# A cross-attention and tree-FFN kernel: GpSimd's second norm, the turn of the probabilities and the exponentials get other slots

## The edit

1. GpSimd: `norm_x(3)` and `add_output_bias(2)` leave the steps of group 0 and stand behind `take_leaves(1)` at its end; `add_output_bias(3)` stands at the end of group 1.
2. TensorE: in groups 0 to 2 `turn_probs` goes behind the last unit product of the next group that stands at the group's end, and `attend` into step 0 of the next group, behind `hidden_units` of its step 4. The last group keeps its order.
3. ScalarE: `take_probs` follows into step 0 of the next group, behind `relu_hi` of step 4. The four exponentials of the lags and those of the softmax are split, two in one slot and two in the next. `take_lag_weights` and `take_x2` stand ahead of `take_output` where both are in one slot.
4. VectorE: `attention_out` goes to steps 1 and 2 of the next group (from the group's end and step 0); `lag_sum` goes from step 2 to step 0 in `LATER`.

```diff
@@ -41,11 +41,11 @@
 
 FIRST = dict(ninth=0, ninth_off=1, weigh=2, lag_sum=3, turn=3, wspec=5, prod2=(6, 7), agg=9, scale=10, outproj=11,
              residual=12, mean1=13, rstd1=14, norm1=15, xturn=16, split=17, route=17, decide=18, path=19, select=20,
-             x=7, q=9, prod=(10, 11), corr=13, top=16, less8=17, scores=20, smax=21, pturn=23,
+             x=7, q=9, prod=(10, 11), corr=13, top=16, less8=17, scores=20, smax=21,
              ninth2=19, ninth2_off=22, weigh2=23)
-LATER = dict(lag_sum=2, turn=1, wspec=3, prod2=(4, 5), agg=7, scale=8, outproj=9,
+LATER = dict(lag_sum=0, turn=1, wspec=3, prod2=(4, 5), agg=7, scale=8, outproj=9,
              residual=10, mean1=11, rstd1=12, norm1=13, xturn=14, split=15, route=16, decide=17, path=18, select=19,
-             x=5, q=7, prod=(8, 9), corr=11, top=14, less8=15, scores=18, smax=20, pturn=23,
+             x=5, q=7, prod=(8, 9), corr=11, top=14, less8=15, scores=18, smax=20,
              ninth2=18, ninth2_off=21, weigh2=22)
 AHEAD = 4
 BUFFERS = 6
@@ -460,17 +460,16 @@
             norm_x(2)
             for g in range(GROUPS):
                 for s in range(STEPS):
-                    if g == 0:
-                        if s == PAIRS + 1:
-                            add_output_bias(2)
-                        if s == 2 * PAIRS:
-                            norm_x(3)
-                        if s == 2 * PAIRS + 3:
-                            add_output_bias(3)
                     if MASKED[g, s] is not None:
                         subtract_high(g, s)
-                    if g + 1 < GROUPS and s == STEPS - 1:
-                        take_leaves(g + 1)
+                if g + 1 < GROUPS:
+                    take_leaves(g + 1)
+
+                if g == 0:
+                    norm_x(3)
+                    add_output_bias(2)
+                if g == 1:
+                    add_output_bias(3)
 
         @block.tensor
         def _(pe):
@@ -720,7 +719,9 @@
                             project_x(i, q_bank(i))
                         if s == at["corr"]:
                             correlate(i)
-                    if s == at["pturn"]:
+                    if g > 0 and s == 0:
+                        attend(g - 1)
+                    if g + 1 == GROUPS and s == STEPS - 1:
                         turn_probs(g)
                     leaf_outputs(g, s)
                     if s == at["scores"]:
@@ -731,7 +732,7 @@
                     hidden_units(j, AHEAD - 2)
                     turn_v(g)
                     hidden_units(j, AHEAD - 1)
-                    attend(g)
+                    turn_probs(g)
                 else:
                     turn_last_v(0)
                     turn_last_v(1)
@@ -796,13 +797,15 @@
                 act.wait_ge(v_ps, j + 1)
                 copy(v_spec[:, j], by_seq(src)).then_inc(v_done, 1)
 
-            def lag_exps(j):
-                act.wait_ge(top_done, j + 1)
-                nc.scalar.activation(neg_max[:], top8[:, :, 0], ACT.Copy, scale=-1.0).then_inc(neg_max_done, 1)
-                act.wait_ge(neg_max_done, j + 1)
-
-                act.wait_ge(less8_done, j + 1)
-                for b in range(G):
+            def lag_exps(j, batches):
+                for b in batches:
+                    if b == 0:
+                        act.wait_ge(top_done, j + 1)
+                        nc.scalar.activation(neg_max[:], top8[:, :, 0], ACT.Copy,
+                                             scale=-1.0).then_inc(neg_max_done, 1)
+                        act.wait_ge(neg_max_done, j + 1)
+
+                        act.wait_ge(less8_done, j + 1)
                     nc.scalar.activation(lag_exp[:, b], by_seq(corr_bank(j))[:, b], ACT.Exp,
                                          bias=neg_max[:, b:b + 1]).then_inc(lag_exp_done, 1)
 
@@ -841,9 +844,9 @@
                 act.wait_ge(v_turned_ps, g + 1)
                 copy(v_sb, by_seq(mlp_ps[0])).then_inc(v_turned, 1)
 
-            def softmax_exps(g):
+            def softmax_exps(g, batches):
                 act.wait_ge(s_bias_done, g + 1)
-                for b in range(G):
+                for b in batches:
                     nc.scalar.activation(probs[:, b], by_seq(turn[2])[:, b], ACT.Exp, bias=s_bias[:, b:b + 1],
                                          scale=ATT_SCALE, accum_out=s_sum[:, b:b + 1]).then_inc(probs_done, 1)
 
@@ -857,28 +860,34 @@
                 at = FIRST if g == 0 else LATER
                 for s in range(STEPS):
                     if g == 0 and s == 1:
-                        lag_exps(1)
+                        lag_exps(1, range(G))
                     if s + AHEAD < STEPS:
                         relu_hi(g, s + AHEAD)
                     if j is not None and s in (STEPS - AHEAD, STEPS - AHEAD + 1):
                         relu_hi(j, s + AHEAD - STEPS)
-                    if s == PAIRS:
-                        take_output(g, 0)
-                    if s == 2 * PAIRS:
-                        take_output(g, 1)
                     if j is not None:
                         if s == at["turn"]:
                             take_lag_weights(j)
                         if s == at["xturn"]:
                             take_x2(j)
+                    if g > 0 and s == 0:
+                        take_probs(g - 1)
+                    if s == PAIRS:
+                        take_output(g, 0)
+                    if s == 2 * PAIRS:
+                        take_output(g, 1)
                     if i is not None:
                         if s == at["x"]:
                             take_x_spectra(i, turn[2])
                         if s == at["less8"] + 1:
-                            lag_exps(i)
+                            lag_exps(i, (0, 1))
+                        if s == at["less8"] + 2:
+                            lag_exps(i, (2, 3))
                     if s == at["smax"] + 1:
-                        softmax_exps(g)
-                    if s == at["pturn"]:
+                        softmax_exps(g, (0, 1))
+                    if s == at["smax"] + 2:
+                        softmax_exps(g, (2, 3))
+                    if g + 1 == GROUPS and s == STEPS - 1:
                         take_probs(g)
                     if s + AHEAD < STEPS:
                         relu_full(g, s + AHEAD)
@@ -918,7 +927,7 @@
             split_weights(w1_raw, w1_hi, w1_in, w1_hi_done, 0)
             act.wait_ge(table_in, 16)
             copy(path_bf[:], table[:, C_PATH:C_PATH + P]).then_inc(table_cast, 1)
-            lag_exps(0)
+            lag_exps(0, range(G))
             take_k(1, mlp_ps[0])
             take_x_spectra(1, hid_ps[1])
             act.wait_ge(sel_in, 16)
@@ -1162,7 +1171,9 @@
                             dropped = drop_ninth(found)
                         if s == at["weigh"]:
                             lag_weights(1, dropped)
-                    elif s == 0:
+                    elif s == 1:
+                        attention_out(g - 1, (0, 1))
+                    elif s == 2:
                         attention_out(g - 1, (2, 3))
                     if j is not None:
                         if s == at["lag_sum"]:
@@ -1215,7 +1226,6 @@
                 if j is not None:
                     split_masked(j, AHEAD - 2)
                     split_masked(j, AHEAD - 1)
-                    attention_out(g, (0, 1))
                 else:
                     last_attention_out()
```

## The program it belongs to

```python
def layer1(x, ctx):                       # x, ctx: 16 x 128 x 128; per feature, along the sequence
    q, k, v = x @ Wq + bq, ctx @ Wk + bk, ctx @ Wv + bv
    corr = irfft(rfft(q) * conj(rfft(k)))
    weights, delay = top_k(corr, 9)
    agg = sum(softmax(weights)[i] * roll(v, -delay[i]) for i in range(9))
    return agg @ Wo + bo

def fff(x, node_w, node_b, w1, b1, w2, b2):
    cur = 0
    for _ in range(4):                    # hard routing through a tree of depth 4
        cur = 2 * cur + 1 + (x @ node_w[cur] + node_b[cur] >= 0)
    sel = one_hot(cur - 15, 16)
    hidden = relu(einsum('nd,ldh->lnh', x, w1) + b1) * sel
    return einsum('lnh,lho->no', hidden, w2) + sel @ b2

def layer2(x):
    q, k, v = fff(x, *q_tree), fff(x, *k_tree), fff(x, *v_tree)
    return softmax(q @ k.T / sqrt(128)) @ v

x = x + layer1(layernorm(x), ctx)
x = x + layer2(layernorm(x))
```

## Where the time went without the edit

| | before |
|---|---|
| median of three runs | 243.22 us |
| profiled execution: its own time, and its span | 243.31 us, 241.5 us |
| TensorE matmuls busy | 218.7 us (91%) |
| VectorE busy | 156.6 us (65%) |
| ScalarE busy | 143.0 us (59%) |
| GpSimd busy | 137.4 us (57%) |
| TensorE's waits for ScalarE at `turn_probs`, L684 | 4.8 us in 4 |
| TensorE's waits for ScalarE at `route`, L584 | 3.2 us in 3, the longest 2.2 |

### One profiled run, no edit

The page is one execution under the profiler, slowest core; times in us unless marked ns, Lnnn a source line. Parts: engine busy times, 40 slices in busy tenths (PEclk is TensorE's granted clock), DMA queues, the critical chain, the costliest instruction groups (busy, mean ns, idle before and its releaser), DMA issues.

```text
span 241.5 us, 3560 instructions
## 1 busy us (share of the span) xinstructions
PE 218.7 (91%) x1113; PEld 175.8 (73%) x1113; DVE 156.6 (65%) x406; ACT 143.0 (59%) x284; POOL 137.4 (57%) x131
## 2 busy tenths in 40 slices
PE   7779887999999769799999997999979979999983
PEld 6677775787888457587888675878857858888862
DVE  3639777796679554677589878467697626455522
ACT  3326653655825356656644596487447764888861
POOL 4390707587757975017735656066646830989860
PEclk9999999999999959999999999999999999999999
DMA  6998000038300000493110000853300019340001
GB/s 210 312 302 274 0 0 3 16 91 171 87 6 0 0 0 3 104 216 88 52 38 0 0 0 20 182 124 86 90 0 0 0 58 222 106 112 2 3 0 43
DMA packets 19171, 18.24 MB, mean 76 GB/s; under 512 B 1360, under 2 KB 18032, under 8 KB 19152
## 3 DMA queue, kind: packets, MB, share of 16 engines
q1 hardware_dynamic: 18960, 17.83, 29.3%
q10 hardware_dynamic: 192, 0.18, 0.3%
HBM read 16.56 MB, written 1.44 MB: 75 GB/s over the span
## 4 chain that ended last, share of the span: by engine, by line
PE 67%; DVE 15%; ACT 8%; issue 5%; POOL 3%; DVEq 0%; POOLq 0%
PE hid_ps L615 7%; PE hid_ps L616 7%; PE hid_ps L617 7%; PE mlp_ps L642 7%; PE mlp_ps L648 7%; PE mlp_ps L643 6%; DVE gated L1110 3%; ACT masked_hi L825 3%; PE turn_ps L536 2%; ACT w_raw L847 2%; PE turn_ps L537 2%; PE mlp_ps L481 2%; PE turn_ps L508 2%; PE hid_ps L624 2%; PE turn_ps L678 2%
## 5 line engine op out<-in xcount | busy, mean ns | idle before, releaser
L457 POOL TENSOR_TENSOR masked_lo<-gated,masked_hi 128x512 fp32r<-128x512 f32 x76 | 97.0, 1290 | 70.4 <-ACT gated L831 69.4
L825 ACT ACTIVATE masked_hi<-gated 128x512 fp32r<-128x512 f32 x76 | 47.9, 630 | 56.1 <-DVE gated L1110 55.9
L1110 DVE SCALAR_TENSOR_TENSOR gated<-hid_ps,b_col,w_raw 128x512 f32<-128x512 f32 x76 | 56.5, 748 | 33.5 <-PE hid_ps L617 30.0
L831 ACT ACTIVATE gated<-gated 128x512 f32<-128x512 f32 x76 | 47.0, 618 | 0.0
L615 PE MATMUL hid_ps<-x_hi,w_hi 128*128 128x512 f32 x96 | 39.6, 413 | 2.7 <-DVE gated L1110 2.2
L642 PE MATMUL mlp_ps<-masked_hi,w_hi 128*128 128x512 f32 x96 | 41.7, 434 | 0.0
L648 PE MATMUL mlp_ps<-masked_lo,w_hi 128*128 128x512 f32 x96 | 38.6, 402 | 0.8 <-POOL masked_lo L457 0.8
L643 PE MATMUL mlp_ps<-masked_hi,w_lo 128*128 128x512 f32 x96 | 38.3, 399 | 0.0
L616 PE MATMUL hid_ps<-x_lo,w_hi 128*128 128x512 f32 x96 | 38.2, 398 | 0.0
L617 PE MATMUL hid_ps<-x_hi,w_lo 128*128 128x512 f32 x96 | 38.1, 396 | 0.0
L1121 DVE SCALAR_TENSOR_TENSOR masked_lo<-hid_ps,masked_hi 128x512 fp32r<-128x512 f32 x20 | 13.8, 689 | 17.6 <-ACT masked_hi L825 17.3
(11 more groups left out here) (140 smaller groups left out, 323.7 us busy)
## 6 DMA issues: line engine op xcount, KB each, us to landing
w_raw<-leaf_rows_dram SPq DMA_DIRECT2D x38, 256.0 KB, 4.6
w_raw<-w_dram SPq DMA_DIRECT2D x6, 512.0 KB, 7.0
ctx_sb<-ctx_dram SPq DMA_DIRECT2D x4, 256.0 KB, 5.2
out_dram<-x_all SPq DMA_DIRECT2D x3, 256.0 KB, 4.3
x_all<-x_dram SPq DMA_DIRECT2D x2, 256.0 KB, 4.2
x_all<-x_dram SPq DMA_DIRECT2D x1, 512.0 KB, 8.8
sel_raw<-sel_rows_dram SPq DMA_DIRECT2D x1, 432.0 KB, 9.5
leaf_rows_dram<-sel_raw SPq DMA_DIRECT2D x4, 96.0 KB, 1.7
```

Of the source, the lines that this page charges most:

```text
L457: nc.gpsimd.tensor_tensor(masked_lo[:, s % BUFFERS], gated[n % GATED_BUFFERS][:], masked_hi[:, s % BUFFERS].bitcast(F32), ALU.subtract).th ...
L825: nc.scalar.activation(masked_hi[:, s % BUFFERS], source, ACT.Relu).then_inc(masked_hi_done, 1)
L831: nc.scalar.activation(buf, buf, ACT.Relu).then_inc(gated_relu_done, 1)
L1110: nc.vector.scalar_tensor_tensor(gated[n % GATED_BUFFERS][:], hid_ps[s % 2][:], b1_col[:, s:s + 1], masks[load % MASK_BUFFERS][:, (n - 1) ...
```

## Forecast, written ahead of the run

TensorE was taken as the bound, busy except at a few waits, so waits were summed: 243.2 - 6 - 4.2 + 9.5 + 0.5 = 243.0 us; with half of one clock loss 244.3 us likeliest, range 239.5 to 249.5.

## Measured

Change in run time: +3.8%.

The changed kernel takes 252.78 us (median of four runs, 251.0 to 255.24) against 243.31 us before (median of four runs): 1.038 times the time, 95% interval 1.031 to 1.045. The longest of the four is left out of that ratio; the median of the other three is 252.15 us. The change makes the kernel slower by 9.5 us, and its time lies outside the predicted range. The profiled execution took 251.0 us, with a span of 249.2 us.

What follows compares the result with a forecast made beforehand.

Steps and rivals of the forecast that it cites:

- the product would wait for `gated`, the relu and the copy: TensorE at `attend`, step 4 of the next group: 2.0 us idle per passage, about 1 us more in groups 1 and 2.
- the transposition of v (`turn_v`): TensorE ahead of `turn_v`: a wait of about 0.5 us, since ScalarE ends the exponentials late.
- the other outcome that the prediction named: At `attend`: early copy, waits 1 to 1.5 us, group 0's gain stands, 238.5 us; faster by over 1% had chance 0.25.
- The last passage: Into the last group: 2.5 us added, `turn_v` included, against 3.5 us at each of the two passages before.
- the waits at `turn_probs` would go in three groups: TensorE ahead of `turn_probs`: waits of 1.42 us go in three of four groups, about 4.2 us saved.
- half of one: Clock behind the 3 us waits: may fall at some 2.5 us each; half of one such loss counted, giving 244.3 us.
- the gain in group 0: Group 0, norm moved to GpSimd's idle time: about 6 us go, about 3.5 idle and some 2.5 of low clock.
- the split of the lag exponentials: Scores of group 1: the split lag exponentials may hold them by 0.5 us.

## Looking back

### Why the prediction was wrong

The prediction was 244.3 us (239.5 to 249.5), no clear change; measured were 252.78 us, 9.5 us slower than before.

The main cause of the measured slowdown is one order in ScalarE's program: the copy of the turned probabilities stands behind `relu_hi` of the next group's step 4, whose input VectorE makes late, while TensorE stands at the product that needs the copy. TensorE waits 2.99, 3.44 and 3.44 us there. With the copy ahead of that relu and nothing else changed, the kernel took 238.0 us, 14.1 us better against the kernel before than the whole change; about 3.9 us of that are the lower clock that follows the idle time (with the waits filled by matmuls of no use the kernel took 248.8 us, 5.6 us more than before), and about 10.2 us are the waiting itself. So without that order the change would have been a gain of 4.6 us.

Point by point:

- That the product would wait for `gated`, the relu and the copy, 3, 3 and 2 us, and the transposition of v (`turn_v`) about 0.5 us each time: right in kind, 1.2 us too low. Forecast 9.5 us in all, measured 9.9 + 0.8. So the other outcome that the prediction named, an early copy, waits of 1 to 1.5 us and 238.5 us, did not come: the copy was late at every passage. The Trainium skill, "PSUM — Partial Sum Buffer", section "Engine vs sequencer instructions", says that ScalarE's queue is strict FIFO; the trace agrees, with ScalarE 2.32 us idle ahead of the relu while a copy that was ready stood behind it. The last passage was forecast shorter, as no lag sum is ahead there; it took 3.44 us like the one before, because `gated` waited 1.27 us for the masks' DMA. The 0.8 us at `turn_v` were put down to late exponentials; they also stand in the kernel in which only the turn of the probabilities was moved, so they do not need the split of the softmax exponentials.
- That the waits at `turn_probs` would go in three groups, 4.2 us: right, 4.8 to 0.6 us.
- The step that failed first is the clock: the sum booked "half of one" stretch at the lower clock for the three waits, some 1.3 us. The runs show about 3.9 us. The profiled execution has one such stretch, which replaces the one in group 0, and a mean clock of 0.985; the other three executions have 0.980, 0.980 and 0.972, so more time at the lower clock. The move of the probabilities alone, put on the kernel before, had a low stretch at all three passages and took 255.36 us, 12.7 us more than before. The sum already had two waits longer than the 2.21 us ahead of the old low stretch and one about as long; half of one stretch for the three was too little.
- The second is the gain in group 0: "about 6 us go". GpSimd's moves alone brought 3.4 us (239.21 us). The low clock went as forecast, but of the 3.5 us idle in the stretch from 81 to 87 us 1.8 stayed, as TensorE's wait at the routing for ScalarE's copy. By the trace VectorE's own work, the norm of group 1 (1.10 us) and the largest lags of group 2 (0.80 us) between its `gated`, made ScalarE nearly as late; no run moved them. The prediction gave all idle time of the stretch to the one engine whose work it could see moving.
- The third is the split of the lag exponentials, 0.5 us forecast, 2.3 us measured: the second pair of exponentials stands behind the relu of another masked step, and the scores wait for it in groups 0 and 1 (1.17 and 1.29 us). With all four together again and the copy first, the kernel took 236.28 us, 2.3 us better than with the copy first alone. It is the same kind of order as at the probabilities, in a smaller size.

Set together by the terms as measured: -3.4 (GpSimd) - 0.5 (routing: 1.83 to 1.33 us) - 4.2 + 9.9 + 0.8 + 2.3 + 3.9 = +8.8 of the 9.5 us. The GpSimd, split and clock terms are differences of whole times, the others waits of one trace. Against the prediction that is 2.6 us more for the clock, 2.1 for group 0, 1.8 for the split and 1.2 for the waits, 7.7 of the 8.5 us missed.

### What to carry to other kernels

Work that is moved to fill a wait of TensorE has to move on all the engines of its chain: look what stands ahead of each link in that engine's own program, and whether that waits for something TensorE has only just started. A ready copy of 0.6 us behind a relu that wasn't ready cost about 10 us of waiting and some 4 us of clock here; one move in the list turned +9.5 into -4.6 us. Count behind each wait of about 3 us also what the clock may take, and when an engine is relieved, ask which other one was as late before booking the whole idle time as gain.

### What the runs showed of the hardware

The granted clock was not a fixed answer to the length of a wait. In one execution of the changed kernel the wait of 3.44 us at the passage to group 2 was followed by matmuls at a clock of 0.50 for some 6 us, and the equal wait of 3.44 us at the next passage, and the one of 2.99 us before, by full clock. These windows stand behind those two waits (the first passage, then the third); in the windows of 6 us ahead of them, which hold the waits, the clock is 1.00 too:

```profile
105.00:111.00 6.00, 6.00 (x28) 4.57 (x27) 3.46 (x6) 3.94 (x7) 2.58 (x2) 1.00 0.15 44
...
212.00:218.00 6.00, 6.00 (x27) 4.79 (x27) 3.90 (x7) 4.45 (x8) 3.67 (x3) 1.00 0.22 71
```

With the four lag exponentials together again all three passages were followed by a low clock. The waits there were 3.24, 4.28 and 3.59 us, so the shortest of them, which was shorter than the 3.44 us that left the clock full, was followed by it as well. Only 1.00 and 0.50 show in stretches that hold no change (0.50 from 157 to 163 us in the changed kernel), so 2.4 and 1.2 GHz. That there are these two levels and none between is also what the Trainium skill, "TensorE: Matmul & The Clock Gate", section "What's actually happening", states.

The changed kernel's time spreads over 4.2 us (251.0 to 255.24), and its mean clock from 0.985 to 0.972, where the kernel with the copy first, which has no such waits, spreads over 1.1 us.
